# Expert tiles of a decoder layer: gathers five ahead instead of three, list buffers in a ring of twelve, and adding scatters chained only where the expert changes

**Profiler page.** One profiled execution on the slowest core, in us unless ns is written; L12 is line 12 of the kernel. 1 busy time (PEld: TensorE's weight loads), 2 busy tenths in 40 slices (PEclk: granted clock), 3 DMA queues, 4 the chain that ended last, 5 costly groups with the idle time before them and its releaser, 6 DMA issues. The chain is left out here.

```text
span 1809.1 us, 34128 instructions
## 1 busy us (share of the span) xinstructions
PE 1513.5 (84%) x8665; PEld 1192.7 (66%) x8666; DVE 1141.0 (63%) x3591; ACT 678.5 (38%) x1818; POOL 712.3 (39%) x1160
## 2 busy tenths in 40 slices
PE   4999999999999997799968888667187888878886
PEld 4888888888888885666656666567155555555554
DVE  5788777777777776699989999866422222222221
ACT  3777677767676776100001000023122222222222
POOL 2111111111111101688846888266633343344343
PEclk9999999999999999999989999655599999899999
DMA  5543333433343445411131111369534444344441
GB/s 168 122 106 95 94 93 93 110 94 93 95 109 92 109 97 216 151 46 47 46 116 36 47 45 34 128 162 259 128 66 74 76 72 73 66 78 79 72 79 35
DMA packets 89767, 172.13 MB, mean 95 GB/s; under 512 B 26384, under 2 KB 26384, under 8 KB 88656
## 3 DMA queue, kind: packets, MB, share of 16 engines
q1 hardware_dynamic: 63584, 122.46, 25.3%
q0 software_dynamic: 18176, 35.80, 11.0%
q10 hardware_dynamic: 7920, 12.93, 2.8%
HBM read 78.10 MB, written 44.79 MB: 68 GB/s over the span
## 5 line engine op out<-in xcount | busy, mean ns | idle before, releaser
L1097 PE MATMUL ps_y<-pairs,taps 128*128 128x288 f32 x1280 | 324.5, 410 | 35.4 <-DVE prods L1170 32.1
L1097 PEld LDWEIGHTS ps_y<-pairs,taps 128*128 128x128 f32 x1280 | 238.3, 190 | 121.1 <-POOL pairs L1041 41.6
L853 ACT ACTIVATE probs<-neg_scores,neg_max 128x256 f32<-128x256 f32 x512 | 255.2, 505 | 26.1 <-DVE neg_max L654 25.9
L1170 DVE TENSOR_TENSOR prods<-ps_y,q_g 128x224 f32<-128x224 f32 (+7 forms) x960 | 251.3, 402 | 17.7 <-issue 8.0
L654 DVE CUSTOM_DVE_ANT_0 neg_scores<-ps_scores,alibi 128x256 f32<-128x256 f32 x512 | 194.8, 418 | 91.0 <-PE ps_scores L519 60.4
L1041 POOL TENSOR_TENSOR pairs<-ctx_g 128x32 f32 (+11 forms) x512 | 215.5, 460 | 43.0 <-PE ps_y L1097 31.8
L1513 POOL DMA_INDIRECT out<-y_row,back x72 | 113.2, 1573 | 293.1 <-ACT y_row L1705 158.3
L1894 DVE TENSOR_TENSOR st_lo<-ps_x,st_hi 128x512 fp32r<-128x512 f32 x72 | 49.8, 691 | 249.2 <-ACT st_hi L1690 249.2
L863 ACT ACTIVATE probs_t<-ps_probs_t 128x512 f32<-128x512 f32 x208 | 124.0, 596 | 130.5 <-PE ps_probs_t L530 130.4
L530 PE MATMUL ps_probs_t<-ident,probs 128*128 128x128 f32 x1024 | 159.2, 279 | 8.9 <-ACT probs L853 8.9
L1588 PE MATMUL ps_x<-ident,srow 128*128 128x128 f32 x288 | 49.1, 296 | 121.0 <-DMA srow<-xn_rows,take 120.8
(11 more groups left out here) (185 smaller groups left out, 3287.2 us busy)
## 6 DMA issues: line engine op xcount, KB each, us to landing
q_stack<-q_hi SPq DMA_DIRECT2D x128, 128.0 KB, 2.3
k_stack<-k_hi SPq DMA_DIRECT2D x128, 128.0 KB, 2.3
taps<-kernel_pad SPq DMA_DIRECT2D x64, 256.0 KB, 3.1
x_in<-in_x SPq DMA_DIRECT2D x16, 512.0 KB, 3.5
q_stack<-q_lo SPq DMA_DIRECT2D x64, 128.0 KB, 2.3
k_stack<-k_lo SPq DMA_DIRECT2D x64, 128.0 KB, 2.3
x_rows<-x_mid SPq DMA_DIRECT2D x16, 512.0 KB, 3.0
ctx_g<-in_ctx_t SPq DMA_DIRECT2D x2, 4096.0 KB, 12.4
```

The costliest lines, as they stand in the source:

```text
L853: last = act.activation(probs[h % 2][:, tt, :], neg_scores[h % 2][:, tt, :], ACT.Exp, bias=neg_max[par][:, h, tt:tt + 1], scale=-1.0, accu ...
L1097: last = pe.matmul(ps_y[par][:, lc, 0:GB * PAIRS], taps[r][:, block_cols:block_cols + P], pairs[par][:, mc, :, :], start=(mc == 0), stop=( ...
L1170: last = dve.tensor_tensor(prods[par][:, :, :, to:to + n, term], y[:, :, :, col:col + n], head_of(q_g, own, q_from, n), ALU.mult)
```

**Starting point.**

| what | value |
|---|---|
| median time | 1803.71 us (1803.37 to 1810.03, 3 runs) |
| profiled execution | 1810.99 us, its span 1809.1 us |
| TensorE products (PE) | 1513.5 us busy, 84% of the span |
| GpSimd (POOL) | 712.3 us busy, 39% |
| scatter, L1513, 72 times | 1573 ns each, idle before it 293.1 us, most of it until y_row |
| DMA | 172.13 MB; software queue 35.80 MB |
| largest item of the chain that ended last | DMA srow<-xn_rows,take 8% |

**Task.**

```python
logits = hs @ router_gate.T                      # hs: layer norm of x, 4096 x 512; 8 experts
probs = softmax(logits)
topk_scores, topk_idx = top_k(probs, 2)          # each token goes to two experts
topk_scores = topk_scores / sum(topk_scores)
...
x = hs[token_slots]                              # 8192 rows, sorted by expert
inter[rows of e] = x @ expert_gate_up[e]         # 512 -> 2*256
h = up * silu(gate)
out_rows[rows of e] = h @ expert_down[e]         # 256 -> 512
out = zeros.at[token_slots].add(out_rows * scores_sorted[:, None])
x = x + out
```

**Patch.** The lists get a ring of 12 buffers (8 before), the gathered rows 6 buffers (4 before), and the gather of a tile is issued 5 tiles ahead (3 before). The hardware loop covers 12 tiles per turn. A scatter waits for the scatter two tiles back always, and for the one just before it only where the expert changes: VectorE writes for each tile the semaphore value to wait for (tile_wait_i), and GpSimd reads it into a register and waits on it. That value is one which the semaphore has long reached where the expert stays the same.

```diff
--- before.py
+++ after.py
@@ -1217,11 +1217,12 @@
         BATCH = 4
         N_BATCHES = NT // BATCH
         ROUNDS = N_BATCHES // 2
-        RING = 8
+        RING = 12
         BUFS = 4
-        AHEAD = 3
+        ROW_BUFS = 6
+        AHEAD = 5
         ROUTE_OPS = 24
-        assert NE == 8 and N_TILES % RING == 0 and N_BATCHES % 2 == 0 and ROUNDS >= 2 and RING == 2 * BUFS
+        assert NE == 8 and N_TILES % RING == 0 and N_BATCHES % 2 == 0 and ROUNDS >= 2 and RING % BUFS == RING % ROW_BUFS == 0
 
         with ExitStack() as scope:
             def sb(name, shape, dt=F32):
@@ -1232,6 +1233,7 @@
             w_router = sb("w_router", [P, EC, NE])
             tile_expert_i = sb("tile_expert_i", [P, N_TILES], I32)
             tile_row_i = sb("tile_row_i", [P, N_TILES], I32)
+            tile_wait_i = sb("tile_wait_i", [P, N_TILES], I32)
 
             def sb_in(part, name, shape, dt=F32):
                 return sbuf(name, shape, dt, part)
@@ -1275,6 +1277,9 @@
                 ones_f = sb_in(routing, "ones_f", [P, NE])
                 tile_iota_i = sb_in(routing, "tile_iota_i", [P, N_TILES], I32)
                 tile_iota = sb_in(routing, "tile_iota", [P, N_TILES])
+                turn_i = sb_in(routing, "turn_i", [P, N_TILES], I32)
+                turn_f = sb_in(routing, "turn_f", [P, N_TILES])
+                new_expert = sb_in(routing, "new_expert", [P, N_TILES])
                 tile_past = sb_in(routing, "tile_past", [P, N_TILES, NE])
                 tile_expert = sb_in(routing, "tile_expert", [P, N_TILES])
                 tile_start = sb_in(routing, "tile_start", [P, N_TILES])
@@ -1282,7 +1287,7 @@
                 pair_row = [sb_in(tiling, f"pair_row{i}", [P, PAIR_ROW]) for i in range(RING)]
                 take = [sb_in(tiling, f"take{i}", [P, 1], U32) for i in range(RING)]
                 back = [sb_in(tiling, f"back{i}", [P, 1], U32) for i in range(RING)]
-                srow = [sb_in(tiling, f"srow{i}", [P, E]) for i in range(BUFS)]
+                srow = [sb_in(tiling, f"srow{i}", [P, E]) for i in range(ROW_BUFS)]
 
                 st = [[sb_in(tiling, f"st_{part}{i}", [P, EC, P], F32R) for part in ("hi", "lo")] for i in range(2)]
                 silu_g = [sb_in(tiling, f"silu_g{i}", [P, FI]) for i in range(2)]
@@ -1328,7 +1333,7 @@
             tiles_known = sem("tiles_known")
             pair_load = [sem(f"pair_load{i}") for i in range(RING)]
             take_ready = sem("take_ready")
-            row_load = [sem(f"row_load{i}") for i in range(BUFS)]
+            row_load = [sem(f"row_load{i}") for i in range(ROW_BUFS)]
             st_done = sem("st_done")
             st_hi_kept = sem("st_hi_kept")
             st_lo_kept = sem("st_lo_kept")
@@ -1405,6 +1410,10 @@
 
                 return kk * (RING // BUFS) + r // BUFS
 
+            def row_turn(kk, r):
+
+                return kk * (RING // ROW_BUFS) + r // ROW_BUFS
+
             block = scope.enter_context(nc.Block())
 
             @block.sync
@@ -1456,13 +1465,15 @@
                     pool.iota(pair_i[:, :, s, BACK], pattern=[[P, NT]], base=0, channel_multiplier=1)\
                         .then_inc(m_consts, 1)
                 pool.iota(tile_iota_i[:], pattern=[[1, N_TILES]], base=0, channel_multiplier=0).then_inc(m_consts, 1)
+                pool.iota(turn_i[:], pattern=[[16, N_TILES // BUFS], [0, BUFS]], base=0, channel_multiplier=0)\
+                    .then_inc(m_consts, 1)
                 pool.memset(ones_b[:], 1.0).then_inc(m_consts, 1)
                 pool.memset(ones_f[:], 1.0).then_inc(m_consts, 1)
                 pool.memset(lane_sum[:], 0.0).then_inc(m_consts, 1)
                 pool.memset(lane_sum_b[:], 0.0).then_inc(m_consts, 1)
                 for par in range(2):
                     pool.memset(pair_rows[par][:], 0.0).then_inc(m_consts, 1)
-                pool.wait_ge(m_consts, 13)
+                pool.wait_ge(m_consts, 14)
 
                 pool.affine_select(out=before_b[:], in_=ones_b[:], compare_op=ALU.is_gt, fill=0.0, base=0,
                                    pattern=[[1, P]], channel_multiplier=-1).then_inc(m_consts, 1)
@@ -1494,21 +1505,30 @@
 
                     n = tile_no(kk, r)
                     wait_apart(pool, take_ready, n + 1, passed)
-                    if not (first_round(kk) and r < BUFS):
-
-                        wait_apart(pool, st_done, n + 1 - BUFS, passed)
+                    if not (first_round(kk) and r < ROW_BUFS):
+
+                        wait_apart(pool, st_done, n + 1 - ROW_BUFS, passed)
                     pool.indirect_dma_start(
-                        out=srow[r % BUFS][:], out_offset=None, in_=xn_rows[:, :],
+                        out=srow[r % ROW_BUFS][:], out_offset=None, in_=xn_rows[:, :],
                         in_offset=bass.IndirectOffsetOnAxis(ap=take[r][:, 0:1], axis=0), bounds_check=N_TOK - 1,
-                        oob_is_err=False).then_inc(row_load[r % BUFS], 16)
+                        oob_is_err=False).then_inc(row_load[r % ROW_BUFS], 16)
 
                 def tile_step(kk, r, last):
                     if exists(last, r, AHEAD):
                         gather(*at(kk, r, AHEAD))
+                    one_back = not (first_round(kk) and r <= BUFS)
+                    if one_back:
+                        landed = pool.value_load(tile_wait_i[0:1, ds(tile_no(kk, r) - 1, 1)], min_val=16,
+                                                 max_val=N_TILES // BUFS * 16)
                     wait_apart(pool, y_ready, tile_no(kk, r) + 1 + Y_START, passed)
-                    if not (first_round(kk) and r == 0):
-
-                        wait_apart(pool, y_scattered[(r - 1) % BUFS], turn(kk, r - 1) * 16 + 16, passed)
+                    if not (first_round(kk) and r < 2):
+
+                        wait_apart(pool, y_scattered[(r - 2) % BUFS], turn(kk, r - 2) * 16 + 16, passed)
+                    if one_back:
+
+                        wait_apart(pool, y_scattered[(r - 1) % BUFS], landed, passed)
+                    elif r:
+                        wait_apart(pool, y_scattered[r - 1], 16, passed)
 
                     pool.indirect_dma_start(
                         out=out_rows, out_offset=bass.IndirectOffsetOnAxis(ap=back[r][:, 0:1], axis=0),
@@ -1516,6 +1536,7 @@
                         oob_is_err=False, compute_op=ALU.add).then_inc(y_scattered[r % BUFS], 16)
 
 
+                pool.wait_ge(tiles_known, 1)
                 for i in range(2 * BATCH):
                     pool.wait_ge(n_stored[i], ROUNDS * 16)
                 for r in range(AHEAD):
@@ -1573,7 +1594,7 @@
                         rank(k, par)
 
                 pe.wait_ge(router_load, 16)
-                pe.wait_ge(m_consts, 14)
+                pe.wait_ge(m_consts, 15)
                 n_transposes(0, 0, 0)
                 route_steps(pe, route_step)
                 pe.wait_ge(summed, N_BATCHES)
@@ -1581,11 +1602,11 @@
 
                 def s_transposes(kk, r):
                     n = tile_no(kk, r)
-                    pe.wait_ge(row_load[r % BUFS], turn(kk, r) * 16 + 16)
+                    pe.wait_ge(row_load[r % ROW_BUFS], row_turn(kk, r) * 16 + 16)
 
                     pe.wait_ge(st_lo_kept, n + 1 - 2 + ST_LO_START)
                     for c in range(EC):
-                        last = pe.transpose(ps_x[:, r % 2, c * P:c * P + P], srow[r % BUFS][:, c * P:c * P + P], ident[:])
+                        last = pe.transpose(ps_x[:, r % 2, c * P:c * P + P], srow[r % ROW_BUFS][:, c * P:c * P + P], ident[:])
                     last.then_inc(st_done, 1)
 
                 def expert(kk, r):
@@ -1828,11 +1849,11 @@
                     if t > GT:
                         dve.wait_ge(m_stats, t - GT)
                         dve.bn_aggr(all_moments[:, t - 1, :], all_stats[:, t - 1, :]).then_inc(m_moments, 1)
-                dve.wait_ge(m_consts, 14)
+                dve.wait_ge(m_consts, 15)
                 for n, (to, of) in enumerate(((backward, backward_i), (first_row, first_row_i), (pair, pair_i),
-                                              (tile_iota, tile_iota_i))):
+                                              (tile_iota, tile_iota_i), (turn_f, turn_i))):
                     dve.tensor_copy(to[:], of[:]).then_inc(const_step, 1)
-                dve.wait_ge(const_step, 4)
+                dve.wait_ge(const_step, 5)
                 dve.wait_ge(m_rstd, 1)
                 rounds(dve, ROUNDS, 2, route_step)
 
@@ -1863,7 +1884,12 @@
                 chain(dve.scalar_tensor_tensor(tile_start[:], tile_expert[:], float(N_TOK), tile_iota[:], ALU.mult, ALU.add))
                 chain(dve.tensor_copy(tile_row_i[:], tile_start[:]))
                 chain(dve.tensor_scalar(tile_expert[:], tile_expert[:], float(NE - 1), None, ALU.min))
-                dve.tensor_copy(tile_expert_i[:], tile_expert[:]).then_inc(tiles_known, 1)
+                chain(dve.tensor_copy(tile_expert_i[:], tile_expert[:]))
+
```

(6 more changed lines are left out.)

**Effect.** The edit saved 6.1% of the run time.

The changed kernel takes 1695.54 us (median of 4 runs, 1693.53 to 1701.08) against 1805.16 us for the kernel before on the same chip (4 runs, 1803.37 to 1810.03). The ratio is 0.9394, 95% interval 0.9362 to 0.9425: faster by 6.1%. The profiled execution of the changed kernel took 1701.08 us, its span is 1699.4 us.

What follows compares the result with a forecast made beforehand. The prediction took a gather-to-scatter loop once per two tiles, 6.6 us per tile, as the bound, then the scatter chain, then TensorE. 72 x (6.8 - 5.4) us is about 100 us; 1803.7 - 101 = 1703 us, range 1684 to 1738.

Steps and rivals of the forecast that it cites:

- The loop drops out: Expert stage: gather-to-gather loop, 13.2 us per two tiles (6.6 per tile), spans four tiles at five ahead, 3.3 us each.
- The scatter chain is next: Expert stage, after the gather loop: each scatter waits for the one before to land, some 5.75 us per tile with gather and gaps.
- waiting one back only where the expert changes takes the chain out: Scatters in the expert stage: with this wait rule the chain of some 5.75 us per tile falls out too.
- GpSimd's own 4 to 5 us per tile: GpSimd in the expert stage: needs about 4 to 5 us per tile, including the new register load.
- load and register-valued wait would stall it by 3 us: GpSimd, strongest counter-case: stalls over 3 us per tile, over 7 us per tile in all, 1820 us; chance of slower 0.03.
- TensorE's 5.4 us per tile: Expert stage, limit left over: 22 products per tile, 5.2 us, plus 0.1 to 0.3 us for gaps and lower-clock stretches.
- The stage before: 6.8 us per tile: Expert stage of the kernel before: mean per tile, from first gate product at 1306.9 to last down product's end at 1797.5.
- 101 was forecast: Expert stage: saving from 72 tiles x (6.8 - 5.4) us, about 100 us, taken off 1803.7 us as 101.
- 1703 us forecast: Whole kernel: likeliest time, 1803.7 - 101 us, range 1684 to 1738; chance 0.95 of faster by over 0.5%.

**Why the prediction was right, and where a term was mis-sized.**

**The main cause.** In the kernel before, GpSimd issued the gather of tile n+3 only behind the scatter of tile n-1, and that scatter waited for y_row, which ScalarE makes from the down products of its tile. TensorE, which also works in order, has the transposes of the rows of tile n+2 ahead of the down products of tile n, so a late gather holds up y_row and scatter of the tile two before it, and with them the gather two tiles later. So a loop went round once per two tiles: gather 4.2 us, transposes, gate and up 2.75 us, down 1.73 us, y_row 0.70 us, scatter issue, gather again, 13.2 us in all, 6.6 us per tile, while TensorE has work for 5.2 us. Issuing the gather earlier in GpSimd's order breaks it. Two kernels with the new scatter rule and four row buffers show it: they differ in the depth alone, and with gathers three ahead the time is 1813.73 us, with gathers four ahead 1697.48 us. The full change, five ahead with six row buffers, takes 1695.54 us against 1805.16 us before, 109.6 us less; a tile takes 5.18 us, and TensorE is busy 50.00 of 50 us. Of the 117.6 us that the expert stage became shorter, 94.7 us are TensorE's waits for gathers, which are gone.

**The loop drops out: right.** It was said that at five ahead the loop spans four tiles, 3.3 us each, and vanishes. After the change no gather stands in the chain of waits in the middle of the stage. The count also holds at the depth between: four ahead gives 13.2 / 3 = 4.4 us, still under 5.18 us, and took 1697.48 us.

**The scatter chain is next: right, and shown.** It was said that chained scatters would then bind at some 5.75 us per tile. With every scatter chained again and the gathers five ahead the kernel took 1729.32 us, and the chain of waits in the middle of the stage is one scatter landing after another, 5.7 us apart, 5.61 us in the mean of the stage. So of the gain the early gathers bring 76.9 us with the scatters chained (1806.24 to 1729.32 us), and the new scatter rule 33.8 us more, but only once the gathers are early: with gathers three ahead it turned 1806.24 us into 1813.73 us. It was also said that waiting one back only where the expert changes takes the chain out. The first five scatters stay chained in the changed kernel too; they start 5.8 to 6.0 us apart, and GpSimd has caught up by the seventh.

**GpSimd's own 4 to 5 us per tile: too high, without consequence.** It was said that GpSimd needs 4 to 5 us per tile with the new register load, and feared that load and register-valued wait would stall it by 3 us. In the changed kernel two scatters with a gather between start 3.24 us apart where GpSimd has a backlog, though the register was loaded for the second:

```profile
1351.22 1.58 POOL L1533 DMA_INDIRECT out<-y_row,back  x1 [3.02 <-DMA out<-y_row,back]
1353.10 1.05 POOL L1511 DMA_INDIRECT srow<-xn_rows,take  x1 [0.30 <-issue]
1354.46 1.57 POOL L1533 DMA_INDIRECT out<-y_row,back  x1 [0.31 <-DVE back L1903]
```

So 3.24 us is enough, under the 5.18 us of a tile. The second also starts before the first can have landed, 3.24 us after it where the median landing takes 4.8 us: this pair is not chained. What the new waits add is about 0.1 us: from y_row's end to the scatter's start it is 1.10 us in the median against 1.00 us before.

**TensorE's 5.4 us per tile: mis-sized by 0.2 us.** The products were put at 5.2 us, which is what was measured (5.18), and 0.1 to 0.3 us was added for gaps and stretches at the lower clock. There were none to speak of: the stage's mean is 375.8 / 72 = 5.22 us. The granted clock, which was 0.90 to 1.00 in the 50 us windows of the stage before, was 1.00 (the level of 2.4 GHz) in all of those from 1350 to 1650 us after. The lowest window before and the same one after, and two rounds of gate and up in the chain before, one at 1400 to 1450 us, where 1.00 was granted, and one that lies mostly in the lowest window:

```profile
1500.00:1550.00 50.00, 39.97 (x151) 27.39 (x150) 10.55 (x34) 11.18 (x20) 18.36 (x14) 0.90 0.45 79
1500.00:1550.00 50.00, 50.00 (x214) 34.80 (x214) 14.54 (x46) 15.59 (x30) 25.04 (x20) 1.00 0.57 97
1434.87 2.75 PE ps_gu L1601 x12
1545.69 4.89 PE ps_gu L1601 x12
```

Between 1370 and 1700 us eight such rounds of the chain before took 3.4 to 4.9 us instead of 2.75, all in windows with less than 1.00 granted; together they are 10.8 us over. That is what the lower clock put on the path in gate and up, beside the 94.7 us of waits.

**The stage before: 6.8 us per tile, read one tile short.** The forecast took 1797.5 us as the end of the last down product. That is the last but one; the last ends at 1798.36 + 1.98 = 1800.3 us. So the stage took 493.4 us, 6.85 us per tile. It became 117.6 us shorter, where 101 was forecast: some 13 us of the difference are TensorE's term, some 3 us this reading.

**The end: 1703 us forecast, 1695.54 us measured.** The 16.6 us too little in the stage stand against 8.3 us by which the profiled execution entered the stage later, most of which differs between executions of kernels with the same routing. That the total came out within 8 us is in part this luck.

**A gap that repeats.** The Trainium skill, "Perfetto Trace Analysis", section "Optimization Strategy", says of a gap that keeps repeating on the engine that should be full that it can mean there isn't enough memory for the next tile, by buffer count or tile size. The gap here did repeat, ahead of 59 of the 72 tiles' transposes, but the runs show another cause: with the four row buffers of before and gathers four ahead instead of three the gap is gone, at 1697.48 us. What was short was lead in the order in which GpSimd issues. The Trainium skill, "Perfetto Trace Analysis", section "DMA Instruction — SWDGE (GPSIMD)", says that the end which the profiler shows for such a transfer is that of writing its descriptors and not that of the data. The trace agrees in that the shown end is not the landing: a scatter shows as 1.57 us on GpSimd and lands 4.8 us after its start, and the kernel with every scatter chained is bound by the latter.

**Why the scatters were chained at all.** The Trainium skill, "DMA: Bandwidth & Descriptors", section "Two DMAs through the same engine are not ordered", says that only the completion semaphore orders them, so two that add into the same row need a wait. No run here shows a lost addition. Two tiles of one expert never hold the same token, since a token's two experts differ, and so the wait for the scatter just before can go except where the expert changes.

**What to carry to other kernels.**

When one queue issues both the input transfer of a later tile and the output transfer of an earlier one, count how many tiles the loop "input, compute, output, next input" spans, and divide the loop's time by it: at three ahead it was 13.2 / 2, at four 13.2 / 3, at five 13.2 / 4 (one less than the lead, as the rows are used two tiles ahead of the output), and the first that fell below the busiest engine's time per tile was deep enough here. Line up the limits behind the first one before judging a change in two parts: gather loop 6.6 us, scatter chain 5.7 us, TensorE 5.18 us, so the scatter rule alone is worth nothing, and 33.8 us after the other. And test a larger lead with the buffers that are there before adding any.

**What was not expected.**

TensorE's granted clock was steadier once it was kept fed: 0.90 to 1.00 in windows of the kernel before in which it was busy 39 to 42 of 50 us, 1.00 throughout when busy 50 of 50 us. Within the kernel before the two do not go together (1.00 granted in a window with 39.17 us busy, 0.93 in one with 42.00), and no run here tests the clock apart.

The label of a releaser was wrong for most of the 62 scatters of the changed kernel to which it puts 140.6 us of idle time until the scatter before had landed. Of the 72 scatters 58 start within 1.3 us of the end of their own y_row, as they do where nothing else holds them. And the last two start 2.80 us apart, where the last scatters of the kernel that chains them all land in 2.7 us and start no less than 3.5 us apart. Where a scatter is chained, among the first five and where the expert changes, the label can be right.
